# Gated attention: inverse deviations of the output norm and of the next layer's norm, as powers on GpSimd between two heads in place of Newton steps on DVE

### What does this kernel compute?

```python
def _L0_attn_a_ref(x, Wq, Wk, Wv, Wg, bg, Wdl, Lparam, Wo, ln_g, ln_b):
    q = (x @ Wq.T).reshape(b, t, H, S)
    k = (x @ Wk.T).reshape(b, t, H, S)
    v = (x @ Wv.T).reshape(b, t, H, HD)
    g = -jax.nn.softplus(x @ Wg.T + bg)
    dl = (x @ Wdl.T).reshape(b, t, H, LV)
    lam = jax.nn.softplus(dl + Lparam[None, None])
    ...
    A = scores * decay * lamw
    y = jnp.einsum('bhts,bshd->bthd', A, v).reshape(b, t, H * HD)
    out = y @ Wo.T + x
    mu = out.mean(-1, keepdims=True)
    var = out.var(-1, keepdims=True)
    return (out - mu) * jax.lax.rsqrt(var + 1e-05) * ln_g + ln_b
```

### Which lines change?

The inverse deviation of the output norm, and of the next layer's norm for groups 0 to 2, is taken by POOL as an addition of eps and a power of -0.5, between the weights of head 5 and head 6 of tile T. One pair of instructions serves tile T - 1, and for T = 5, 9 and 13 also the group of four tiles before it (columns T - 5 to T - 1, the first four for the next layer's norm). DVE keeps the statistics (`bn_stats`, `bn_aggr`) and signals `out_stats`; it no longer adds eps, makes the guess or does the Newton steps, and it waits for `out_rs` ahead of the residual. POOL's loop over pairs of heads is one pass shorter, and the last two heads stand behind it, with the power in between. After the last tile the power comes with no heads around it.

```diff
--- before.py
+++ after.py
@@ -97,7 +97,7 @@
         tmp_ln = sb("tmp_ln", [P, D])
         minus_half = sb("minus_half", [P, 1])
         least = sb("least", [P, 2])
-        var_eps = sb("var_eps", [P, GROUP])
+        var_eps = sb("var_eps", [P, GROUP + 1])
         nmr = sb("nmr", [P, NT])
         unused = sb("unused", [1, 1])
         BIG = sb("BIG", [P, 24576])
@@ -190,6 +190,8 @@
         tr_ev = [sem("tr_ev0"), sem("tr_ev1")]
         values_done = sem("values_done")
         lnb_added = sem("lnb_added")
+        out_stats = sem("out_stats")
+        out_rs = sem("out_rs")
 
 
 
@@ -1746,10 +1748,6 @@
                     dve.wait_ge(xn_ready[k], others)
                 norm_apply(k, g)
 
-            def norm_steps(t):
-                for _ in range(3):
-                    newton(rs_y[:, t], mv[:, t, 1], rs_t[:, t])
-
             def norm_apply(k, g):
                 for T in range(GROUP * g, GROUP * g + GROUP):
                     ts(XN[:, T, :], X[:, T, :], mv[:, T, 0:1], rs_y[:, T:T + 1], ALU.subtract,
@@ -1933,10 +1931,10 @@
             def out_norm_stats(T):
                 dve.wait_ge(values_done, 2 + H * (T + 1))
                 link(nc.vector.bn_stats(stats[:, T, :], bank(6 + T % 2, D)))
-                link(nc.vector.bn_aggr(mv[:, T, :], stats[:, T, :]))
-                link(rsqrt_guess(rs_y[:, T:T + 1], mv[:, T, 1:2]))
+                nc.vector.bn_aggr(mv[:, T, :], stats[:, T, :]).then_inc(out_stats, 1)
 
             def out_norm_residual(T):
+                dve.wait_ge(out_rs, T + 1)
                 link(ts(tmp_ln[:], bank(6 + T % 2, D), mv[:, T, 0:1], rs_y[:, T:T + 1], ALU.subtract, ALU.mult))
                 link(tt(tmp_ln[:], tmp_ln[:], lng[:], ALU.mult))
                 dve.wait_ge(lnb_added, 1)
@@ -1986,29 +1984,23 @@
                                 clamp(T + 1, 0, k)
                         if it == 0 and 0 < T < NT - 1:
                             distance_row(T + 1)
-                        if it == 0 and stop > 1 and g > 0 and T % GROUP == 1:
-                            norm_steps(group)
                         if T in EARLY_X and stop > 1 and it in (1, 2):
 
                             (quantise_scales, quantise_round)[it - 1](0, "x", EARLY_X.index(T))
                         if T > 0 and it == 1:
                             out_norm_stats(T - 1)
-                        if T > 0 and it == 2:
-                            norm_steps(slice(T - 1, T))
                         if T > 0 and it == 3:
                             out_norm_residual(T - 1)
 
 
                     if stop > 1 and g > 0 and T % GROUP == 0:
-                        link(norm_stats(1, g - 1))
-                        link(rsqrt_guess(rs_y[:, group], mv[:, group, 1]))
+                        norm_stats(1, g - 1).then_inc(out_stats, 1)
                     if stop > 1 and g > 0 and T % GROUP == 1:
                         if g - 1 == NG // NB:
 
                             dve.wait_ge(q_done, 4)
                         norm_apply(1, g - 1)
             out_norm_stats(NT - 1)
-            norm_steps(slice(NT - 1, NT))
             out_norm_residual(NT - 1)
             if stop > 1:
                 layer_norm_start(1, NG - 1)
@@ -2317,8 +2309,8 @@
 
                 pool.wait_ge(ln_stats, rs_count(k, g) + 1)
                 t = slice(GROUP * g, GROUP * g + GROUP)
-                link(nc.gpsimd.tensor_scalar(var_eps[:], mv[:, t, 1], LN_EPS, None, ALU.add))
-                link(ptt(rs_y[:, t], var_eps[:], minus_half[:].broadcast_to([P, GROUP]), ALU.pow))
+                link(nc.gpsimd.tensor_scalar(var_eps[:, 0:GROUP], mv[:, t, 1], LN_EPS, None, ALU.add))
+                link(ptt(rs_y[:, t], var_eps[:, 0:GROUP], minus_half[:].broadcast_to([P, GROUP]), ALU.pow))
                 link(ptt(nmr[:, t], mv[:, t, 0], rs_y[:, t], ALU.mult))
                 nc.gpsimd.tensor_scalar(nmr[:, t], nmr[:, t], -1.0, None, ALU.mult).then_inc(rs_ready, 1)
 
@@ -2375,6 +2367,18 @@
                     s = P * (i - 2)
                     ptt(e[:, s:s + P], e[:, s:s + P], small_wt(h), ALU.mult).then_inc(ew_ready, 1)
 
+            def out_deviation(T):
+
+                if T == 0:
+                    return
+                lo = T - 1
+                pool.wait_ge(out_stats, T + (T - 1) // GROUP)
+                if T % GROUP == 1 and T > GROUP:
+                    lo = T - 1 - GROUP
+                v = var_eps[:, 0:T - lo]
+                link(nc.gpsimd.tensor_scalar(v, mv[:, lo:T, 1], LN_EPS, None, ALU.add))
+                ptt(rs_y[:, lo:T], v, minus_half[:].broadcast_to([P, T - lo]), ALU.pow).then_inc(out_rs, 1)
+
             def wt_before(T):
                 return ew_before(T) - H * T
 
@@ -2382,11 +2386,16 @@
                 pool.wait_ge(wn_ready[T % 2], 16 * (T // 2 + 1))
                 if T % NI < SMALL:
                     for h in range(H):
+                        if h == H - 2:
+                            out_deviation(T)
                         small_weights(T, h)
                 else:
-                    with pool.Fori(0, H // 2) as it:
+                    with pool.Fori(0, H // 2 - 1) as it:
                         for k in range(2):
                             weights(T, it, k)
+                    out_deviation(T)
+                    for k in range(2):
+                        weights(T, H // 2 - 1, k)
                 if stop > 1 and T - 1 in EARLY_X:
                     quantise(0, "x", EARLY_X.index(T - 1))
 
@@ -2399,6 +2408,7 @@
                 if stop <= 2 * f + 1:
                     return
                 if f == 0:
+                    out_deviation(NT)
                     inverse_deviation(1, NG - 1)
                 else:
                     for k in range(NG // NB):
```

### What did one profiled run look like?

The page is one execution under the profiler, slowest core; times in us unless marked ns, Lnnn a source line. Parts: engine busy times, 40 slices in busy tenths (PEclk is TensorE's granted clock), DMA queues, the critical chain, the costliest instruction groups (busy, mean ns, idle before and its releaser), DMA issues.

```text
span 1175.8 us, 19152 instructions
## 1 busy us (share of the span) xinstructions
PE 1003.6 (85%) x6123; PEld 587.5 (50%) x6123; DVE 945.9 (80%) x2455; ACT 645.9 (55%) x1083; POOL 512.0 (44%) x786
## 2 busy tenths in 40 slices
PE   6979999996888996667899999999999857688878
PEld 4467777745676875445322222232222235466756
DVE  5688997728999964799999999989999669777562
ACT  3644545423444553224378898878888822354343
POOL 1255444203545531354485565777352325504331
PEclk9999999997999999888589999999999979899979
DMA  6733222403332201000000001112110000000001
GB/s 183 250 138 117 72 71 72 178 38 121 110 112 89 72 1 55 13 1 1 1 1 1 1 2 36 55 37 73 37 37 20 1 25 1 1 1 2 1 0 37
DMA packets 50409, 60.57 MB, mean 52 GB/s; under 512 B 2154, under 2 KB 46098, under 8 KB 49812
## 3 DMA queue, kind: packets, MB, share of 16 engines
q1 hardware_dynamic: 50324, 59.51, 15.4%
HBM read 40.56 MB, written 18.94 MB: 51 GB/s over the span
## 4 chain that ended last, share of the span: by engine, by line
PE 49%; DVE 29%; issue 7%; POOL 5%; DMA 5%; ACT 4%; DVEq 0%; POOLq 0%; ACTq 0%
DVE BIG L2126 7%; PE PS L1097 7%; PE PS L1073 7%; PE PS L823 6%; PE PS L794 5%; PE PS L1083 3%; PE PS L813 3%; DMA MID<-skew 2%; PE PS L1273 2%; PE PS L782 2%; PE PS L785 2%; PE PS L1060 2%; DMA skew<-MID 2%; DVE MID L1849 2%; PE PS L1289 2%
## 5 line engine op out<-in xcount | busy, mean ns | idle before, releaser
L2126 DVE TENSOR_REDUCE BIG<-PS 128x1 f32<-128x512 f32 x512 | 319.1, 683 | 23.8 <-PE PS L1073 22.1
L1567 ACT ACTIVATE MID<-PS 128x1024 f32<-128x1024 f32 x193 | 192.0, 1026 | 37.1 <-PE PS L1083 35.5
L1073 PE MATMUL PS<-MID 64*128 64x512 bf16 x512 | 165.4, 404 | 7.5 <-DVE BIG L2126 3.5
L1083 PE MATMUL PS<-MID 64*128 64x512 bf16 x512 | 126.4, 388 | 2.8 <-ACT MID L1567 2.0
L1073 PEld LDWEIGHTS PS<-MID 64*128 64x128 bf16 x512 | 38.3, 94 | 172.3 <-DVE BIG L2126 148.7
L1097 PE MATMUL PS<-MID,BIG 128*32 128x512 f32 x772 | 114.6, 609 | 0.2
L2359 POOL TENSOR_TENSOR MID<-MID 128x256 f32<-128x256 f32 x64 | 49.7, 777 | 131.8 <-ACT MID L1414 131.8
L794 PE MATMUL PS<-BIG,XNT 128*128 (+4 forms) x256 | 101.2, 518 | 0.0
L823 PEld LDWEIGHTS PS<-BIG,MID 128*128 128x128 f32 x832 | 97.3, 192 | 6.4 <-issue 3.8
L823 PE MATMUL PS<-BIG,MID 128*128 (+1 forms) x832 | 98.1, 275 | 0.0
L962 PE MATMUL PS<-WGUT,XNT 128*128 128x352 f32 x128 | 55.6, 591 | 48.5 <-DVE MID L2068 34.4
(11 more groups left out here) (324 smaller groups left out, 2266.0 us busy)
## 6 DMA issues: line engine op xcount, KB each, us to landing
skew<-MID SPq DMA_DIRECT2D x16, 1024.0 KB, 4.7
MID<-skew SPq DMA_DIRECT2D x16, 1024.0 KB, 5.4
BIG<-sums SPq DMA_DIRECT2D x2, 2048.0 KB, 11.9
MT<-in_L_ffn_up_weights SPq DMA_DIRECT2D x5, 512.0 KB, 3.7
NW<-in_L_ffn_down_weights SPq DMA_DIRECT2D x5, 512.0 KB, 3.7
BIG<-sums SPq DMA_DIRECT2D x4, 512.0 KB, 4.8
BIG<-sums SPq DMA_DIRECT2D x2, 1024.0 KB, 7.5
NW<-in_L_ffn_up_weights SPq DMA_DIRECT2D x4, 512.0 KB, 3.6
```

The source lines that it names most:

```text
L1073: mm(d_bank(D_AT[e]), Q1T[u % 2][rows, h // 2, P * i:P * i + P], KT[u % 2][rows, h // 2, BANK * c:BANK * c + BANK], start=True, stop=True) ...
L1083: last = mm(slot[:, BANK * k:BANK * k + BANK], KT[u % 2][rows, r, P * j:P * j + P], Q2T[rows, r, BANK * c:BANK * c + BANK], start=True, st ...
L1567: nc.scalar.activation(PSLOT[n % NP], slot, ACT.Exp).then_inc(a_left, 1)
L2126: nc.vector.reduce_max(MX[:, u % 2, i, h, c:c + 1], d_bank(n), AX.X).then_inc(d_left, 1)
```

### How long did it take before?

| | |
|---|---|
| median of 3 runs | 1173.93 us (1172.97 to 1176.37) |
| the profiled execution | 1177.56 us, span 1175.8 us |
| PE busy | 1003.6 us (85%) |
| DVE busy | 945.9 us (80%), 2455 instructions |
| ACT busy | 645.9 us (55%) |
| POOL busy | 512.0 us (44%), 786 instructions |
| DMA, mean over the span | 52 GB/s |

### What was expected?

DVE was taken as the limit in part of the tiles only, PE or DMAs elsewhere. Of 13.6 us in the chain, the last 1.5 give about 0.5 and the other 12 lose a quarter, leaving some 9.5: 1164.5 us, range 1157 to 1172.

### Did it help?

Run time went down by 1.2%.

With the change the kernel takes 1160.59 us (median of 4 runs, 1159.49 to 1163.23), against 1174.78 us for the kernel before in the same comparison (4 runs, 1172.97 to 1176.37): 14.2 us less, ratio 0.9875 with a 95% interval of 0.9856 to 0.9893. The profiled execution took 1163.23 us, its span is 1161.4 us, 14.4 us less than before.

What follows compares the result with a forecast made beforehand.

Steps and rivals of the forecast that it cites:

- the share of the Newton steps in the chain of waits: Small linked DVE instructions' share of the chain: 5.1 us of 30, 7.0 of 60 and 1.5 of 10, together 13.6 us.
- the stretches bound by PE: Tiles where PE is busy throughout, as from 440 to 450 us: no gain from a lighter DVE.
- The DVE-bound stretches: Tiles where DVE is the limit, as from 350 to 360 us: chain shares of 5.1 and 7.0 us, less a quarter.
- the quarter taken off: Of 12 us, a quarter given back where PE's work comes next or POOL slows other DVE instructions.
- The short tiles: Chain runs through the distance rows' DMAs, 41% of 290 to 340 us: no gain from a lighter DVE.
- The last tile: Exposed 1.5 us of small DVE instructions, replaced by POOL's addition and power (at most 1.04 us): about 0.5 us gained.
- GpSimd has room: POOL idles 1.57 us ahead of a head's weights, about what addition and power need; DVE needs the result two heads later.
- The strongest way to slower: Power delays weights of heads 6 and 7, 1.3 us in 15 tiles: 19.5 us lost, 1180 us; slower by over 0.3%: 0.05.

### Why was the prediction right, and what its sum had wrong?

**The main cause.** The kernel became 14.2 us faster (1174.78 to 1160.59 us) mainly because DVE lost work in two stretches of about 30 us in which it had no idle time, from the middle of the fifth 128-row tile of each sequence to that of the sixth. They shrank from 28.50 to 22.63 us and from 30.39 to 23.42 us until PE was busy throughout; with the PE-bound tiles right behind them, where some of it was lost again, the gain is 11.9 us. From the statistics of the fourth tile to those of the seventh, both sequences together took 175.0 to 175.1 us in all three kernels that keep the small DVE instructions of these tiles and 163.2 to 163.9 us in all four that don't. Some 1.7 us of it (an estimate, half of 3.4 us) came by TensorE's clock: each of the three, with PE waiting for DVE, had one fall to 0.50 (1.2 GHz) for 3.4 us there, and none of the four had one. With the change made in these places alone (66 of the 209 small DVE instructions) the kernel took 1167.16 us and the gated attention was ahead by 14.6 us at its last tile, 2.3 us of them scatter from before the first changed place, where the full change gave 16.35; with it made everywhere else, by 3.3 us and without a measurable difference in the whole. With the power on GpSimd kept and the same 66 instructions put back on DVE, unread, the kernel took 1176.24 us against 1175.38 us before. What counts is DVE's time there, not the wait for the results.

**Direction and mechanism: right.** The forecast was 1164.5 us, 9.4 us less, from the share of the Newton steps in the chain of waits. That the stretches bound by PE give nothing held: the last three tiles of the first sequence took 26.21, 33.47 and 57.00 us before and 26.27, 33.47 and 56.99 after, though each lost 11 instructions, 1.7 us of DVE's time.

**The DVE-bound stretches: right in kind, and the quarter taken off was not lost there.** The forecast took 5.1 us from the chain for the first sequence and 7.0 us for the second, and counted on three quarters, 9 us. The stretches gave 5.9 us, and 7.0 and 1.25 us; PE took 2.1 us back a tile later, and 11.9 us were left. The chain's share counted the Newton steps alone; the addition of eps and the guess, 0.15 us each, went too. And the chain gave the steps their length in the company of POOL, up to 1.2 us for one column:

```profile
355.46 1.27 POOL L2331 TENSOR_TENSOR XN<-XN 128x512 f32<-128x512 f32 x1
355.55 1.20 DVE L1723 SCALAR_TENSOR_TENSOR rs_y<-rs_t,rs_y 128x1 f32<-128x1 f32 x1
356.78 0.16 DVE L1721 SCALAR_TENSOR_TENSOR rs_t<-rs_y 128x1 f32<-128x1 f32 x1
356.80 1.06 POOL L2336 TENSOR_TENSOR XN<-XN,MID 128x512 f32<-128x512 f32 x1
356.97 0.91 DVE L1722 TENSOR_TENSOR rs_t<-rs_t,mv 128x1 f32<-128x1 f32 x1
```

This is the timeline of the kernel before. A step of 0.16 us that starts while GpSimd runs ends only when GpSimd's instruction ends, at 356.75 and 357.9 us; all 28 steps of the attention that took over 0.2 us end 13 to 21 ns behind a GpSimd instruction. The gain was less than what was taken away: DVE was busy with its other instructions for 21.8 us of that stretch before and for 23.2 us after, so 8.3 us taken away (7.55 us busy and 22 gaps of 0.035) shortened it by 7.0 us. The Trainium skill, SBUF — State Buffer, section "SBUF: two separate sides", says that an instruction of VectorE with two inputs in SBUF and one of GpSimd that reads SBUF exclude each other for their whole length. The trace agrees: every step that stretched (the longest 694, 909 and 1196 ns for the three kinds, median 160) reads two SBUF operands, while the addition of eps and the guess, with one, were never above 175 ns, though 18 of these 40 ran beside a GpSimd instruction.

**The short tiles: the step that failed.** The forecast gave them nothing, since 41% of their chain were the DMAs of the distance rows. In the profiles they gave 4.5 us net. The 1.7 us of it in the first sequence are within scatter: without any change there, two profiles were 2.7 us apart. The 2.7 us in the second are real: these tiles took 76.5 us in both kernels that keep DVE's instructions there and 73.5 to 74.6 us in the five that don't. 2.05 us of them came in the fourth tile of the sequence, where DVE had no idle time at all. A chain shows one path; here DVE was a second one close behind (argued from its idle time, not run by itself), and the tiles shortened by a part of what it lost, while the rest became idle time, as in the fourth tile of the first sequence, from 0 to 3.4 us.

**The last tile: too low.** 0.5 us was forecast, 1.15 us measured: from the start of the statistics' last instruction to that of the residual it went from 2.34 to 1.19 us. The forecast had only the four-column power of 1.04 us as a bound; with one column it takes 0.57 us.

**What is given back: the right size by luck, in the wrong place.** The forecast took 3 us off for PE's own work and for GpSimd in DVE's way. PE did take 2.1 us back late in the second sequence, where it was the limit and a stretch grew from 29.92 to 32.05 us, but the lead at the end of the gated attention was still 17.5 us (11.9 us, 4.5 us from the short tiles and 1.15 us from the last). What made 14.4 us of it in the profiled executions is a loss of 4.1 us some 570 us further on, against small gains on the way. TensorE's granted clock was 0.50 (1.2 GHz) over 8 us between the second FFN and the linear attention, for 0.99 (2.4 GHz) before, and the same products took longer. In the ten microseconds ahead of the fall PE had been busy for 4.8 of 10. Before, the clock fell as well (0.83 in the mean of 1010 to 1030 us) but was back in time. The clock was at half there in the profiles of all four kernels that were ahead by 14.6 us or more at the last tile, and full in the two that were ahead by 3.3 and 4.4 us. The Trainium skill, TensorE: Matmul & The Clock Gate, section "Part 1: The HAM clock gate", says that the gate between these two levels follows how busy the array has been; that fits a stage with much waiting. Why it falls at this point for one lead and not for the other isn't shown; nothing here was run to force it either way.

**GpSimd has room: right.** The strongest way to slower, 1180 us, had the power delaying the last two heads' weights. Without GpSimd's addition and power (signal only, the deviations stale) the kernel took 1161.24 us, with them twice 1161.72 us, and with them once 1160.59 us. The work fits the gap in which GpSimd waits for the next exponential. Done twice it no longer does everywhere: DVE then waited for GpSimd's weights for 0.85 us in the DVE-bound stretch of the second sequence, which took 24.71 us for 23.42, and for 2.5 us in the tile behind it, where PE was the limit and the time stayed.

**Not settled.** In the two kernels whose gain is small (the change made only outside these places, and the 66 instructions put back) the whole time scatters between 1170 and 1181 us, as that of the kernel before does (1172.7 to 1182.0), and their medians show less than their profiles do (nothing, for spans that are 5.5 and 6.6 us shorter; they are short executions set against a long one of the kernel before). The parts don't add up in medians: 8.4 us for the DVE-bound places alone and nothing for the rest, against 14.2 us for both. In the attention itself they do within the scatter of the short tiles, 14.6 (12.35 from the first changed place on) and 3.3 us against 16.35.

### What carries over to other kernels?

Mark one instruction per tile and list, stretch by stretch, the idle time of the engine that gets lighter: where it is zero and the next engine has slack, most of the work taken away becomes time, down to the next engine's busy time (here 6.45 and 8.3 us taken away gave 5.9 and 7.0); where it is not, most of it becomes idle time. Take several profiles of the same place before a gain of 1 or 2 us is believed: unchanged stretches here differed by up to 1.5 us. A chain of waits sized the large part well and missed the tiles in which the lightened engine was the second path. And count small steps at what the trace shows where they stand: the same step took 0.16 us in a gap of GpSimd and up to 1.20 us beside it.

### What did the runs show of the hardware?

GpSimd's power on 128 partitions took 0.57 us for one column, 1.04 for four and 1.20 for five: a fixed part of about 0.41 us and 0.16 us for each column (worked out from the first and the last). A signal from DVE to GpSimd and back, with 0.22 and 0.57 us of work, took 1.19 us from the start of `bn_aggr` to the residual. A DVE step of one column with two SBUF inputs took 0.16 us alone and up to 1.2 us beside a GpSimd instruction. Where PE waited for DVE in two stretches (3.5 of 28.5 and 5.4 of 30.4 us in the kernel before), the granted clock fell to 0.50 once for 3.4 us in each of three profiles; in the four in which PE hardly waited there it did not fall. And a lead of 19.3 us became one of 15.2 us some 570 us behind the change, in a stage that the change does not touch, where the granted clock was 0.50 for 0.99.
